# Attention and expert kernel: the negated maximum goes into spare rows of the score matmul by DMA instead of through picking matmuls

### Which function is being tuned?

```python
x = L0_attn_x                                            # (32, 256, 128) float32
def attn(x):                                             # 16 heads of 8
    h = x + positional_encoding
    q, k, v = (h @ Wq + bq), (h @ Wk + bk), (h @ Wv + bv)   # split into 16 heads
    scores = einsum('bshd,bthd->bhst', q, k) / sqrt(8)
    out = einsum('bhst,bthd->bshd', softmax(scores), v) @ Wo + bo
    return layernorm(h + out) * gamma + beta
x = x + layernorm(attn(layernorm(x)))
x = x + layernorm(ffn(layernorm(x)))     # 8 experts, top-k of the tokens by affinity
return x
```

### What does the change do?

The three parts of the negated maximum are now written into row 6 of the first three groups of eight rows in each half of `qks` (two DMAs per batch, from `nmT`), against ones in the key's rows. One more DMA per batch first puts zeros over row 6 of the queries, because the maximum must be taken without the old line. Eight DMAs at the start put the ones in. The picking matmuls and the making of `picker` are gone. The maximum of a batch now runs two slots earlier (from slot 2 of a step to slot 1 of the next). On GpSimd the splitting of the maximum and the last part of Q and K move forward, the third LayerNorm's shift on VectorE moves from position 7 to 9, and the transposition of the maximum's parts joins that of `o_norm` in slot 3. ScalarE's copy to `nmT` moves from behind exponential 5 to behind exponential 3.

```diff
 # SyncE
+def lines_of_max(q, c):
+    bm, cm = batch(q, c, 1)
+    if live(bm, cm):
+        sp.wait_ge(nmT_done, nth(bm, cm, 1, 1))
+        settled(sp)
+        for f in range(2):
+            lines = slice(HALF * f + NPROD, HALF * f + NPROD + 3 * DH, DH)
+            sp.dma_start(qks[lines, cm, :, 0], nmT[HALF * f:HALF * f + 3 * HH, cm % 2]).then_inc(nm_spread[cm], 16)
...
+sp.dma_start(qks[NPROD::DH, cc, :, 0], flat[:, 0]).then_inc(spread[cc], 16)
 newest = -1
 for n, (qpart, kpart) in enumerate(zip(QPART, KPART)):
     if max(qpart, kpart) > newest:
         newest = max(qpart, kpart)
+        if newest == 1:
+            lines_of_max(q, c)
...
 # GpSimd, new order: z2g, z2b, rsqrt(3), parts of the maximum, rsqrt(0), qk_rest,
 #                    rsqrt(2), last part of Q and K, x1, h, h_bo, rsqrt(1)
...
 # ScalarE, behind slot 3
+if live(b1, c1) or live(bm, cm):
+    act.wait_ge(misc_full, add(misc_use(q, c, "on"), 1))
+if live(bm, cm):
+    if has_prior(bm, cm, 2):
+        pb, pc = batch(bm, cm, -2)
+        act.wait_ge(nm_spread[pc], add(32 * pb, 32))
+    nc.scalar.copy(nmT[:, cm % 2], misc[:, S:S + S // 2].bitcast(BF16)).then_inc(nmT_done, 1)
...
 # VectorE
-b, cc = batch(q, c, 1 if u < 4 else 2)
+b, cc = batch(q, c, 1 if u < 2 else 2)
...
-if k == 7 and live(b2, c2):
+if k == 9 and live(b2, c2):
     if has_prior(b2, c2, 1):
         dve.wait_ge(x1_done, nth(b2, c2, 1, 0))
     norm_apply(2, b2, c2, z3, z2b)
...
 # TensorE, each slot
 if u == 0:
-    pe.wait_ge(misc_free, add(misc_use(*batch(q, c, -1), "nmT"), 1))
+    if on(q, c, 0):
+        pe.wait_ge(ones_in, 32 * NB4)
+    pe.wait_ge(nm_spread[c], add(32 * q, 32))
...
-        nc.tensor.matmul(ps_st[u % 2][:, g], ks[rows, c, i, kt * P:(kt + 1) * P],
-                         qs[rows, c, i, :], start=True, stop=False)
-    for g in (n, 2 + n):
-        f, i = hs[g]
-        rows = slice(HALF * f, HALF * (f + 1))
-        last = nc.tensor.matmul(ps_st[u % 2][:, g], picker[rows, i], nmT[rows, c % 2],
-                                start=False, stop=True)
+        last = nc.tensor.matmul(ps_st[u % 2][:, g], ks[rows, c, i, kt * P:(kt + 1) * P],
+                                qs[rows, c, i, :], start=True, stop=True)
```

More of the change, by code:

```diff
@@ L58, in nth @@
     return add(4 * k * q, k * c + m)
-MISC = (("hT", (3,)), ("QK", (3,)), ("OT", (-1,)), ("onT", (-1,)), ("Wo", (-1,)), ("nmT", (1,)), ("xnT", (-3,)), ("VL", (3, -3)))
+MISC = (("hT", (3,)), ("QK", (3,)), ("OT", (-1,)), ("on", (1, -1)), ("Wo", (-1,)), ("xnT", (-3,)), ("VL", (3, -3)))
 def misc_use(q, c, name):
@@ L231, in build @@
             nmT = sa("nmT", [P, 2, S], BF16)
-            pick_sum = sa("pick_sum", [P, HH])
-            picker = sa("picker", [P, HH, P], BF16)
+            flat = sa("flat", [P, 2, S], BF16)
             o_aug = sa("o_aug", [P, 2, S])
@@ L295, in build @@
             bvo_done, bvo_ps = sem("bvo_done"), sem("bvo_ps")
-            v_done, turned, logit_done, picker_done = sem("v_done"), sem("turned"), sem("logit_done"), sem("picker_done")
+            v_done, turned, logit_done = sem("v_done"), sem("turned"), sem("logit_done")
+            nm_spread = [sem(f"nm_spread{n}") for n in range(NB4)]
+            nmT_done, flat_done, ones_in = sem("nmT_done"), sem("flat_done"), sem("ones_in")
             nm0_done, nmr_done, nm1_done, nm2_done = (sem(f"nm{n}_done") for n in range(4))
@@ L345, in run @@
                         b, cc = batch(q, c, 3)
+                        if not live(b, cc):
+                            lines_of_max(q, c)
                         if live(b, cc):
@@ L350, in run @@
                                 settled(sp)
-                            if isinstance(q, int) and 4 * q + c in (-3, -1):
-                                sp.wait_ge(zero_done, 2 if 4 * q + c == -3 else 3)
+                            if on(q, c, -3):
+                                sp.wait_ge(zero_done, 3)
+                                sp.wait_ge(flat_done, 2)
+                                for f in range(2):
+                                    lines = slice(HALF * f + NPROD, HALF * f + NPROD + 3 * DH, DH)
+                                    for n in range(NB4):
+                                        sp.dma_start(qks[lines, n, :, 1], flat[0:3 * HH, 1]).then_inc(ones_in, 16)
+                            sp.dma_start(qks[NPROD::DH, cc, :, 0], flat[:, 0]).then_inc(spread[cc], 16)
                             newest = -1
@@ L420, in run @@
                         b4, c4 = batch(q, c, 4)
+                        if live(br, cr):
+                            rsqrt(3, br, cr)
                         if live(b2, c2):
@@ L429, in run @@
                                 pool.tensor_tensor(out=z2b[:, t], in0=z2g[:, t], in1=bet_sb[:], op=ALU.add).then_inc(bet_done, 1)
-                        if live(br, cr):
-                            rsqrt(3, br, cr)
-                        if live(b4, c4):
-                            rsqrt(0, b4, c4)
-                        if live(b3, c3):
-                            pool.wait_ge(part0_done, nth(b3, c3, 1, 1))
-                            pool.tensor_tensor(out=qk_rest[:], in0=qk[:], in1=qk_part[:, c3 % 2, 0::5], op=ALU.subtract
-                                               ).then_inc(rest_done, 1)
-                        if live(b2, c2):
-                            rsqrt(2, b2, c2)
                         if live(bm, cm):
@@ L447, in run @@
                             if has_prior(bm, cm, 1):
-                                pool.wait_ge(misc_full, add(misc_use(*batch(q, c, -1), "nmT"), 1))
+                                pool.wait_ge(misc_full, add(misc_use(*batch(q, c, -1), "on"), 1))
                             settled(pool)
@@ L457, in run @@
                             pool.tensor_tensor(out=parts[2], in0=rest, in1=parts[1], op=ALU.subtract).then_inc(nm2_done, 1)
+                        if live(b4, c4):
+                            rsqrt(0, b4, c4)
+                        if live(b3, c3):
+                            pool.wait_ge(part0_done, nth(b3, c3, 1, 1))
+                            pool.tensor_tensor(out=qk_rest[:], in0=qk[:], in1=qk_part[:, c3 % 2, 0::5], op=ALU.subtract
+                                               ).then_inc(rest_done, 1)
+                        if live(b2, c2):
+                            rsqrt(2, b2, c2)
+                        if live(b3, c3):
+                            pool.wait_ge(part1_done, nth(b3, c3, 1, 1))
+                            pool.tensor_tensor(out=qk_part[:, c3 % 2, 4:0:-3], in0=qk_rest[:], in1=qk_part[:, c3 % 2, 2:4], op=ALU.subtract
+                                               ).then_inc(part2_done, 1)
                         if live(b2, c2):
@@ L484, in run @@
                             pool.wait_ge(bvos_done, ST)
[L485 to L489, removed]
                         if live(b3, c3):
@@ L562, in run @@
                                 pb, pc = batch(b3, c3, -2)
-                                act.wait_ge(spread[pc], add(16 * NPROD * pb, 16 * NPROD))
+                                act.wait_ge(spread[pc], add(16 * (NPROD + 1) * pb, 16 * (NPROD + 1)))
                             act.wait_ge(misc_free, add(misc_use(q, c, "QK"), 1))
@@ L573, in run @@
                         slot(q, c, 3)
+                        if live(b1, c1) or live(bm, cm):
[5 more added lines that the diff above has]
+                            nc.scalar.copy(nmT[:, cm % 2], misc[:, S:S + S // 2].bitcast(BF16)).then_inc(nmT_done, 1)
+                            if not live(b1, c1):
+                                act.wait_ge(nmT_done, nth(bm, cm, 1, 1))
+                                act.sem_inc(misc_free, 1)
                         if live(b1, c1):
-                            act.wait_ge(misc_full, add(misc_use(q, c, "onT"), 1))
                             nc.scalar.copy(onT[:], misc[:, 0:S]).then_inc(misc_free, 1)
@@ L587, in run @@
                         slot(q, c, 5)
-                        if live(bm, cm):
-                            act.wait_ge(misc_full, add(misc_use(q, c, "nmT"), 1))
-                            nc.scalar.copy(nmT[:, cm % 2], misc[:, 0:S // 2].bitcast(BF16)).then_inc(misc_free, 1)
                         slot(q, c, 6)
@@ L627, in _ @@
                         dve.memset(qks[:, n].bitcast(F32), 0.0).then_inc(zero_done, 1)
[L628 to L634, removed]
+                    dve.memset(flat[:, 0], 0.0).then_inc(flat_done, 1)
+                    dve.memset(flat[:, 1], 1.0).then_inc(flat_done, 1)
                     def turn_weights():
@@ L681, in slot_max @@
                     def slot_max(q, c, u):
-                        b, cc = batch(q, c, 1 if u < 4 else 2)
+                        b, cc = batch(q, c, 1 if u < 2 else 2)
                         if not live(b, cc):
                             return
-                        uu = (u + 4) % 8
+                        uu = (u + 6) % 8
                         t, pair = uu // 4, uu % 4 * 2
@@ L775, in _ @@
```

(27 more changed lines are left out.)

### What does the profiler show before the change?

The page is one execution under the profiler, slowest core; times in us unless marked ns, Lnnn a source line. Parts: engine busy times, 40 slices in busy tenths (PEclk is TensorE's granted clock), DMA queues, the critical chain, the costliest instruction groups (busy, mean ns, idle before and its releaser), DMA issues. The chain is left out here.

```text
span 985.5 us, 26124 instructions
## 1 busy us (share of the span) xinstructions
PE 876.8 (89%) x9246; PEld 575.2 (58%) x9246; DVE 701.1 (71%) x1501; ACT 587.9 (60%) x1068; POOL 613.6 (62%) x1137
## 2 busy tenths in 40 slices
PE   1489999999999999999999625999998999999892
PEld 1245555555555555555554314778887787788782
DVE  5458998889888998988888733765646474647344
ACT  1347888888888888888887423433353445334423
POOL 5434777777777777777764447465357737863527
PEclk9999999999999999999999856999999999999996
DMA  1323423323232332334341102111012102111102
GB/s 40 82 74 109 117 72 100 80 81 87 73 105 66 95 80 80 95 92 130 104 123 56 49 22 53 50 33 33 12 55 68 42 21 80 52 33 50 49 1 65
DMA packets 96530, 66.72 MB, mean 68 GB/s; under 512 B 9280, under 2 KB 92352, under 8 KB 96448
## 3 DMA queue, kind: packets, MB, share of 16 engines
q1 hardware_dynamic: 84528, 50.62, 18.9%
q0 software_dynamic: 4096, 8.40, 3.2%
q10 hardware_dynamic: 7824, 6.63, 2.3%
HBM read 27.86 MB, written 12.58 MB: 41 GB/s over the span
## 5 line engine op out<-in xcount | busy, mean ns | idle before, releaser
L690 DVE TENSOR_REDUCE nm<-ps_s 128x4 f32<-128x1024 f32 x256 | 312.3, 1220 | 60.2 <-PE ps_s L814 57.1
L524 ACT ACTIVATE probs<-ps_st 128x1024 f32<-128x1024 f32 x256 | 261.8, 1023 | 24.8 <-PE ps_st L801 22.9
L829 PE MATMUL ps_av<-probs,vst 128*32 128x256 f32 x2048 | 164.2, 392 | 0.9 <-ACT o_aug L546 0.6
L796 PE MATMUL ps_st<-qks 64*128 64x256 bf16 x1024 | 129.0, 276 | 0.0
L801 PE MATMUL ps_st<-nmT,picker 64*128 64x256 bf16 x1024 | 126.3, 270 | 0.0
L1355 PE MATMUL ps_d<-wd_sb,hid 128*64 128x128 f32 x1408 | 115.3, 273 | 0.9 <-DVE hid L1285 0.9
L814 PE MATMUL ps_s<-qks 64*128 64x256 bf16 x1024 | 102.0, 278 | 15.4 <-DVE nm L690 13.8
L1355 PEld LDWEIGHTS ps_d<-wd_sb,hid 128*64 128x64 f32 x1408 | 111.4, 137 | 4.8 <-issue 3.2
L1186 ACT ACTIVATE silu<-ps_g 128x512 f32<-128x512 f32 x128 | 76.3, 596 | 60.2 <-PE ps_g L1344 58.0
L1285 DVE TENSOR_TENSOR hid<-silu,ps_u 128x512 f32<-128x512 f32 x88 | 60.2, 685 | 68.4 <-PE ps_u L1344 34.8
L406 POOL TENSOR_TENSOR rstd<-veps,neghalf 128x2 f32<-128x2 f32 x128 | 91.0, 711 | 5.3
(11 more groups left out here) (171 smaller groups left out, 1862.2 us busy)
## 6 DMA issues: line engine op xcount, KB each, us to landing
qks<-qk_part SPq DMA_DIRECT2D x192, 128.0 KB, 2.4
x_in<-x SPq DMA_DIRECT2D x32, 128.0 KB, 2.1
x_res<-x SPq DMA_DIRECT2D x32, 128.0 KB, 2.3
x_scratch<-x SPq DMA_DIRECT2D x32, 128.0 KB, 1.9
xn_scratch<-xn SPq DMA_DIRECT2D x32, 128.0 KB, 1.8
wu_sb<-x_scratch SPq DMA_DIRECT2D x32, 128.0 KB, 2.2
out<-wu_sb SPq DMA_DIRECT2D x32, 128.0 KB, 1.9
wg_sb<-wg ACTq DMA_DIRECT2D x8, 256.0 KB, 3.1
```

What stands on the lines that cost most here:

```text
L524: nc.scalar.activation(probs[:, u % 4], ps_st[u % 2][:], ACT.Exp, scale=SCALE).then_inc(exp_done, 1)
L690: dve.tensor_reduce(out=heads2[:, :, pair:pair + 2], in_=ps_s[:], axis=AX.X, op=ALU.max, negate=True).then_inc(max_done, 1)
L796: nc.tensor.matmul(ps_st[u % 2][:, g], ks[rows, c, i, kt * P:(kt + 1) * P], qs[rows, c, i, :], start=True, stop=False)
L829: last = nc.tensor.matmul(ps_av[32 * g:32 * g + 32, f], vst[:, c, kt, HH * f + i], probs[:, u % 4, g], start=(s2 == 0 and kt == 0), stop=( ...
```

### What were the times without the change?

| | before |
|---|---|
| measured time | 987.15 us (986.69 to 988.11) |
| the profiled execution | 987.37 us, its span 985.5 us |
| TensorE busy | 876.8 us (89%) |
| VectorE busy | 701.1 us (71%) |
| ScalarE busy | 587.9 us (60%) |
| GpSimd busy | 613.6 us (62%) |
| largest VectorE group: maximum, line 690 | 312.3 us, 256 of 1220 ns |
| largest ScalarE group: exponential, line 524 | 261.8 us, 256 of 1023 ns |
| picking matmuls, line 801 | 126.3 us, 1024 |

### What was expected?

It took the limit as shared between TensorE and VectorE in the attention stage. Gain of 0.44 us less losses left 0.2 to 0.35 us per step, 6 to 11 us over about 31 steps: 977.5 us, range 967 to 984 us.

### What happened to the run time?

Slower: a run takes 1.1% more time than it did.

The changed kernel takes 997.82 us (median of 4 runs, 997.71 to 998.75) against 986.92 us before in the same session. The ratio is 1.011, with a 95% interval of 1.0096 to 1.0124. It is slower by about 11 us, where 977.5 us was forecast.

A forecast was written before the change was run, and what follows sets the result against it.

The forecast's parts named there:

- the gain of 0.44 us: Two of eight slots where VectorE waits for TensorE: four picking matmuls fewer save 0.22 us each, 0.44 us per step.
- the 0.17 us of waiting: VectorE's one wait for a GpSimd result in the old schedule, 0.17 us, forecast to vanish and already counted.
- The crowded slot: Third LayerNorm's shift (0.71 us) joins the addition of y (0.41 us) in one VectorE slot; estimated 0.15 us lost.
- The small loss allowed for it: Copy to nmT moves into ScalarE's fuller half, which may cost 0 to 0.1 us per step.
- The strongest way to be slower: ScalarE's later exponential 4 plus the crowded VectorE slot cost 0.6 us per step, giving 992 us; slower by over 0.2%: 0.07.

### Why was the prediction wrong?

**The main cause.** The change moved two things that were meant to be harmless. The third LayerNorm's shift on VectorE went from position 7 to position 9, and a GpSimd subtraction of 128x512 elements (the last part of Q and K, 1.16 us) went forward. In the new schedule the VectorE pair begins 0.1 us behind the GpSimd operation, and instead of the 0.59 us that it takes undisturbed it takes 1.40 us. It lies on the path that sets the step: the maximum behind it starts late, TensorE waits for the maximum's buffer (1.15 us, against 0.35 us without the collision), and the step is 0.81 us longer. The trace shows the collision in 27 steps of the 32, with a mean of 1.39 us for the pair; 27 x (1.39 - 0.59) = 21.6 us is what VectorE loses, and its busy time over the program differs by 21.3 us. With the GpSimd operation put back behind h (the addition of the positional encoding), everything else as changed, the kernel took 977.59 us in place of 997.82 us. With only a wait that keeps the two apart it took 977.27 us. And in the kernel before, with its picking matmuls, bringing the same two operations together took it from 992.61 to 1008.29 us.

**Why one holds up the other.** The traces show that in a pair that starts just behind the GpSimd operation the first takes about 1145 ns instead of 340 ns, that the pair ends about 0.33 us after GpSimd's end whatever the offset, that the GpSimd operation is not lengthened (1158 against 1159 ns), and that the maxima, which read PSUM, keep their 1217 ns. The Trainium skill, "SBUF — State Buffer", section "SBUF: two separate sides", says that VectorE and GpSimd share a pair of ports that one instruction holds exclusively until it ends, that it concerns VectorE operations in a two-port mode or with two SBUF inputs, and that the loser blocks fully. The trace agrees in that the delay follows GpSimd's end: with 1.07 us of the GpSimd operation left the pair took 0.81 us more, and with 0.71 us left 0.46 us more, each 0.25 us less than what was left. Which mode the shift runs in is not shown by any run here, so the ports are the Trainium skill's explanation and not a result of the runs.

Not every VectorE operation is held up by this GpSimd operation. In the kernel before, it ran over the statistics of y, which also read SBUF:

```profile
414.84 1.16 POOL L488 TENSOR_TENSOR qk_part<-qk_rest,qk_part 128x512 bf16<-128x512 f32 x1
414.99 0.48 DVE L660 BATCH_NORM_STATS2 stats<-y 128x6 f32<-128x128 f32 x2
```

The pair of statistics starts 0.15 us behind GpSimd and takes 0.48 us, as it does elsewhere. The same GpSimd operation thus had a large VectorE neighbour in the old schedule too, which it did not lengthen; moving it exchanged this neighbour for the shift.

**The step that failed.** The forecast was a sum, per step, of 0.44 us gained by the picking matmuls that go, 0.15 us lost in the slot that the shift and the addition of y now share, and up to 0.1 us lost on ScalarE. The shift entered it with its duration from the old place. The durations on VectorE were taken as fixed while GpSimd's order changed under them. So the sum had no term for the collision, which is 0.81 us per step, almost twice the gain of 0.44 us. GpSimd entered the forecast only by a result that comes in time or late (the 0.17 us of waiting), not by what would run beside what.

The sum has a slip besides: its terms give 0.44 - 0.15 - (0 to 0.1) = 0.19 to 0.29 us per step, not up to 0.35 us, and so 6 to 9 us over 31 steps, while 977.5 us lies 9.7 us below the 987.15 us of then.

**What held.**

- Only the slots in which VectorE waits for TensorE turn removed matmuls into time. Two such slots were read from the trace, 0.22 us each; slots 1 and 7 became shorter by 0.20 and 0.22 us. The other six slots had their picking matmuls removed too, and none of slots 0, 2, 3, 5 and 6 became shorter by more than 0.04 us.
- The crowded slot was put at a loss of 0.15 us for slots 3 and 4 together. With the collision gone they took 3.77 us against 3.70 us, a loss of 0.07 us, half of what was allowed. In the kernel before with only the shift moved, the step grew by 0.16 us and the time by 6.7 us, but the loss stood in slot 5.
- ScalarE's copy to nmT now comes before exponential 4, and TensorE does wait for exponentials in slots 3 to 5 (up to 0.46 us in the trace). With the collision gone slots 3 and 5 are no longer than before, so this wait reaches no maximum. The small loss allowed for it was not seen.
- The DMAs were expected to cost nothing. The two kernels without the collision carry all of them, and their step is 0.37 us shorter than before, so they cost the step little if anything. No run takes them out alone.
- These two kernels took 977.59 and 977.27 us, where 977.5 us had been forecast for the whole change. That it fits so closely is in part luck: the step gained 0.37 us and not the 0.31 us behind the forecast, 31 steps of it are 11.5 us, and only 8.4 to 8.7 us arrived. The first addition of y came 0.8 to 2.2 us later than in the kernel before, so the start did not stay as it was; why is not shown.

**What was off without consequence.** The step was put at 15.86 us by counting operations in a stretch; the starts of the additions of y lie 15.61 us apart. The forecast did not rest on it. The strongest way to be slower was named as ScalarE plus the crowded slot, with 992 us. It had the right slot and the wrong reason: the slot grew by 0.92 us, and 0.82 us of that went with the collision. That moving the shift alone gave 992.61 us in the kernel with picking matmuls is a coincidence, since the 992 us was meant for the kernel without them.

**The balance.** Against the kernel before, removing the picking matmuls, with the new schedule, gains 8.4 us when nothing collides (977.59 against 985.95 us). The changed kernel lost 10.9 us (997.82 against 986.92 us). The difference, 19.3 us, is the price of the collision; the two kernels' times differ by 20.2 us, of which 1 us is that the kernel before was slower by that much in the first session.

### What carries over to other kernels?

When an operation is moved on GpSimd or VectorE, list what will run beside it on the other engine, not only what it waits for. Durations read from the old schedule hold only for the old neighbours, and which neighbour it is matters: here the same GpSimd operation left the statistics alone and held up the shift. In a profile the collision does not show as idle time or as a wait; it shows as one group whose mean is far above that of a twin of the same shape, with the minimum and maximum wide apart, and a look at GpSimd in the same microsecond confirms it. A wait that looks wasteful can be the repair: here GpSimd waited about 1 us per step for the shift, and the kernel was 2% faster than without the wait.

### What did the runs show of the hardware?

- A float32 VectorE operation of 128x128 elements with a per-partition scalar, SBUF to SBUF, took 340 ns on average with nothing large beside it, and up to 1146 ns beside a GpSimd operation of 1.16 us that had started 0.1 us earlier. GpSimd's own duration did not change.
- VectorE's statistics (BATCH_NORM_STATS2) over the same shape, from SBUF, were not held up: beside the same GpSimd operation, which had 0.50 to 1.01 us left, the pair took 0.47 to 0.48 us in 22 steps of the kernel before.
- VectorE's maximum over 128x1024 elements of PSUM took 1217 to 1220 ns on average, 1.21 to 1.23 us beside a GpSimd operation of 1.16 us and 1.19 to 1.23 us with none beside it.
- The delay follows GpSimd's end and is not a slower rate: over the steps of the two kernels with the collision GpSimd was 0.09 to 0.45 us ahead, and the pair took 1.40 down to 1.05 us and ended 0.33 to 0.35 us after GpSimd, wherever the trace holds both of its operations in one piece.
